# Graph attention on one core: entities loaded twice, eight load buffers, entity sums inside the first group's steps

## The chip, the cores and the metric

One NeuronCore of a Trainium2 chip. Times are device microseconds of one execution; the kernel's time is the median of several runs. TensorE (PE) multiplies matrices into PSUM, VectorE (DVE), ScalarE (ACT) and GpSimd (POOL) work elementwise, SyncE (SP) issues transfers. Each engine runs its own list of instructions in order, and lists meet in semaphores.

## What is computed

4096 items and 4096 entities with 64 features each, and an adjacency `adj` of 4096 x 4096 int32 that holds 0 or 1:

```
scores = (x @ W @ a1)[:, None] + (entity_embs @ W @ a2)[None, :]
e      = where(adj > 0, leaky_relu(scores, 0.2), -9e15)
att    = softmax(e, axis=1)
h      = elu(att @ entity_embs + x)
out    = layernorm(x + h)
```

So each item has one number p, from x, and each entity one number q, from its features; the scores are their sums.

## The kernel before

**Groups and steps.** The 32 tiles of 128 items form five groups of 4, 8, 8, 8 and 4 tiles. A step is one group against one block of 128 entities: 32 steps a group, 160 in all. Two blocks make a pair, four a load.

**The adjacency.** POOL loads it (`load(n)`, L301), 40 loads of four blocks for one group, and the transfer turns int32 into fp8: 256 KB land for a group of four tiles, 512 KB for one of eight. Load n has the buffer n % `RAWS`; with five buffers it waits until TensorE has turned the pairs of load n - 5. Load 7, the last of the first group, is issued in two halves. TensorE turns each pair (`turn_pair`, L776), so that entities lie on partitions, and ScalarE stores the result (`store_pair`, L359) as a mask in a ring of 44 steps.

**Before the first step.** All 16 pairs of the first group are needed at once: `add_hist` (L792) counts, for each item, which of 32 levels of q its entities have; `spread_hist` and `decode(0)` find each item's highest one from it, and `make_row` and `take_row` turn that into a row. The levels need q of all entities: `q_columns`, `q_scale` (VectorE), with `q_highest` and `q_to_all` on TensorE, which stand between the transposes of pair 1 and pair 2. Then `p_columns`, `p_highest` and `find_shift` do the like for p. `p_row` writes p of all items as rows of 512: TensorE transposes them into `acc`, ScalarE (L350) scales them into `pb`. `entity_part` (L705) sums the entities over the blocks, for items without any neighbour; it is first used after step 27.

**A step.** VectorE's `masked` (L618, once a pair) and `exponents` (L625) write into one of five slots of `wts`, ScalarE takes the exponential (`weights`, L372), and TensorE multiplies with the entities and with ones (`weigh`, L826 and L829), three steps behind. TensorE first turns those pairs that step s asks for: the ring is filled ahead, so that the steps 0 to 20 of the first group take up all 16 pairs of the second, and from then on step s asks for pair (s + 44) / 2; pairs 32 and 33 are load 16 and belong to step 22.

```
for j in range(made_by(s - 1), made_by(s)):
    turn_pair(j)
...
if s >= LAG and not (g and b == LAG - 1):
    weigh(*divmod(s - LAG, NB))
```

**The entities** stand in HBM as 128 rows of 32 blocks. `load_entities` (L282) brings them into `ent_sb` in the order of the pairs, in four transfers of 2048-row halves with runs of 256 B, two issued by SP and two by ACT at the start. SP waits for all four before it issues the loads of x.

Of the kernel before, what the change touches and what calls it, by code (L numbers as in the profile page):

```python
# [17 lines left out]
CHUNK = 4  # L18
CHUNKS = STEPS // CHUNK
LATE = NB // CHUNK - 1  # L20
RAWS = 5
RING = 44
SLOTS = 5
XS = 4
# [31 lines left out]
FINISH_AT = {7: 0, 13: 1, 17: 2, 18: 3, 19: 4, 20: 5, 24: 6, 25: 7}  # L56
ROWS = N // 512
CODES_AT = 7


def attention_layernorm(nc, x, adj, ent_blocks, turned_in, weights_in, out):
# [22 lines left out]
    with ctx:  # L84
# [10 lines left out]
        mask = sb("mask", [P, RING // 2, P * T], u16)  # L95
        pb = sb("pb", [P, N], fp32)
        ent_sb = sb("ent_sb", [P, NB, F], fp32)
        x_sb = sb("x_sb", [P, NT, F], fp32)
        wts = sb("wts", [P, SLOTS, P * T], fp32)
        xm = sb("xm", [P, XS // 2, P * T], u16)  # L100
# [11 lines left out]
        above = sb("above", [P, T, CODES], fp32)  # L112
        acc_sb = sb("acc_sb", [P, P * T // 2], fp32)
        wsum_sb = sb("wsum_sb", [P, 2 * P], fp32)
        qcol = sb("qcol", [P, NB], fp32)
        qneg = sb("qneg", [P, NB], fp32)
        place = sb("place", [P, NB], fp32)
# [53 lines left out]
        row_ps = misc[:, :].bitcast(bf16)  # L171

        w_in = sem("w_in")
        ent_in = sem("ent_in")
        adj_in = [sem(f"adj_in{i}") for i in range(RAWS)]
        late_in = sem("late_in")
# [8 lines left out]
        rep_done = sem("rep_done")  # L185
        qcol_step = sem("qcol_step")
        qm_done = sem("qm_done")
        qm_mm = sem("qm_mm")
        q_two_done = sem("q_two_done")
        q_diag_done = sem("q_diag_done")  # L190
# [5 lines left out]
        pcol_step = sem("pcol_step")  # L196
        p_mm = sem("p_mm")
        p_rows = sem("p_rows")
        p_top_done = sem("p_top_done")
        p_top_mm = sem("p_top_mm")  # L200
        p_all_done = sem("p_all_done")
# [82 lines left out]
        @block.sync  # L284
        def _(sp):
            sp.dma_start(w_sb[:, :], weights_in).then_inc(w_in, 16)
            load_entities(sp, 0)
            sp.wait_ge(ent_in, 64)
            for g in range(NG):
                sp.dma_start(x_sb[:, TILE0[g]:TILE0[g] + SIZES[g], :], rows(x, g)).then_inc(x_in, 16)  # L290
            for g in range(NG):
                if g < NG - 1:
                    sp.wait_ge(y_done, g + 1)
                else:
                    sp.wait_ge(last_done, 1)
                sp.dma_start(rows(out, g), y[:, 0:SIZES[g], :]).then_inc(out_done, 16)
            sp.wait_ge(out_done, 16 * NG)
# [41 lines left out]

        @block.scalar  # L340
        def _(act):
            load_entities(act, 1)
            act.wait_ge(const_done, 2)
            act.activation(rstd[:, :], mhalf[:, :], ACT.Exp)

# [89 lines left out]
                    p_row(0)  # L435
            copy_hist(0)
            for c in range(1, ROWS):
                p_row(c)
            act.wait_ge(bias_done, 3)
            for g in range(NG):  # L440
                for b in range(NB):
# [25 lines left out]
        def _(dve):  # L467
# [12 lines left out]
            dve.wait_ge(wa_done, 1)  # L480

            def q_columns():
                dve.wait_ge(ent_in, 64)
                dve.tensor_tensor(ent_wa2[:, :, :], ent_sb[:, :, :], wa_row[:, 1, :].unsqueeze(1).to_broadcast([P, NB, F]),  # L484
                                  ALU.mult).then_inc(qcol_step, 1)
                dve.wait_ge(qcol_step, 1)
                dve.tensor_reduce(qcol[:, :], ent_wa2[:, :, :], AX.X, ALU.add).then_inc(qcol_step, 1)  # L487
                dve.wait_ge(qcol_step, 2)
                dve.tensor_reduce(qm[:, 0:1], qcol[:, :], AX.X, ALU.max).then_inc(qm_done, 1)
                dve.tensor_scalar(qneg[:, :], qcol[:, :], -1.0, None, ALU.mult).then_inc(qcol_step, 1)  # L490
                dve.wait_ge(qcol_step, 3)
                dve.tensor_reduce(qm[:, 1:2], qneg[:, :], AX.X, ALU.max).then_inc(qm_done, 1)  # L492

            def q_scale():

                dve.wait_ge(qm_mm, 1)
                dve.tensor_reduce(q_two[:, :], misc[0:2, 0:P], AX.X, ALU.max).then_inc(q_two_done, 1)
                dve.wait_ge(q_two_done, 1)
                dve.wait_ge(ident_done, 3)
                dve.tensor_scalar(q_diag[:, :], identf[0:2, 0:2], q_two[:, :], None, ALU.mult).then_inc(q_diag_done, 1)  # L500
                dve.wait_ge(qg_mm, 1)
                dve.tensor_copy(qg[:, :], misc[:, P:P + 2]).then_inc(qg_done, 1)
# [12 lines left out]
                dve.tensor_scalar(qrange[:, :], qrange[:, :], 1.0 / CODES, None, ALU.mult).then_inc(q_step, 1)  # L515
                dve.wait_ge(q_step, 5)
                dve.reciprocal(qinv[:, :], qrange[:, :])
                dve.scalar_tensor_tensor(qbase[:, :], qstep[:, :], FLOOR - 127.0, qmin_neg[:, :], ALU.mult,
                                         ALU.subtract).then_inc(q_step, 1)
                dve.wait_ge(q_step, 6)  # L520
                dve.tensor_scalar(key_slope[:, 0:1], qstep[:, :], -1.0, None, ALU.mult)
                dve.tensor_scalar(key_slope[:, 1:2], qstep[:, :], -ALPHA, None, ALU.mult)
                dve.tensor_scalar(place[:, :], qcol[:, :], qmin_neg[:, :], qinv[:, :], ALU.add, ALU.mult).then_inc(q_step, 1)
                dve.wait_ge(q_step, 7)
                dve.wait_ge(iota_done, 1)
                dve.tensor_tensor(offs, place[:, :].unsqueeze(2).to_broadcast([P, NB, CODES]),
                                  steps_k[:, :].unsqueeze(1).to_broadcast([P, NB, CODES]), ALU.subtract).then_inc(offs_done, 1)
                dve.wait_ge(offs_done, 1)
                dve.tensor_scalar(offs, offs, 1.0, None, ALU.min).then_inc(offs_done, 1)
                dve.tensor_scalar(steps_key[:, :], steps_k[:, :], SPAN, None, ALU.mult)  # L530
                for c in range(2):
                    dve.tensor_tensor(stack[:, c, :], identf[:, 2 * Q * c:2 * Q * c + Q], identf[:, 2 * Q * c + Q:2 * Q * c + 2 * Q],
                                      ALU.add).then_inc(stack_done, 1)
# [145 lines left out]
            def finish_last():  # L679
# [19 lines left out]
                for part in (6, 7, 8):  # L699
                    finish(g, part)  # L700

            def entity_part(k):

                f = slice(0, Q) if k == 0 else slice(Q, F)
                dve.tensor_reduce(ent_part[:, f], ent_sb[:, :, f].rearrange("p b f -> p f b"), AX.X, ALU.add).then_inc(part_done, 1)  # L705

            q_columns()
            q_scale()
            p_columns()
            p_highest()  # L710
            find_shift()
            for k in range(2):
                entity_part(k)
            decode(0)
            take_row(0)
            masked(0)
# [1 line left out]
            for g in range(NG):  # L718
                for b in range(NB):
# [3 lines left out]
                    if g + 1 < NG and b == DECODE_AT:  # L723
                        decode(g + 1)
                    exponents(g, b)
                    if s == 2:
                        dve.wait_ge(p_rows, ROWS)
                    if b % 2 == 0 and s + 2 < STEPS:
                        masked(s // 2 + 1)
            finish_last()  # L730
# [2 lines left out]
        def _(pe):  # L733
# [6 lines left out]
            def q_highest():  # L740
                pe.wait_ge(qm_done, 2)
                pe.wait_ge(ident_done, 3)
                pe.matmul(misc[0:2, 0:P], qm[:, :], identf[:, :], start=True, stop=True).then_inc(qm_mm, 1)  # L743

            def q_to_all():
                pe.wait_ge(q_diag_done, 1)
                pe.matmul(misc[:, P:P + 2], onesf[0:2, :], q_diag[:, :], start=True, stop=True).then_inc(qg_mm, 1)

            def p_row(c):

                pe.wait_ge(pcol_step, 2)
                if c >= 2:
                    pe.wait_ge(p_rows, c - 1)
                for t in range(4):
                    ins = pe.transpose(acc[c % 2][:, P * t:P * t + P], pcol[:, 4 * c + t:4 * c + t + 1].to_broadcast([P, P]), identf[:, :])  # L755
                ins.then_inc(p_mm, 1)
# [57 lines left out]
            def weigh(g, b):  # L814
                i = NB * g + b
                pe.wait_ge(w_done, i + 1)
                if i == 0:
                    pe.wait_ge(p_rows, ROWS)
                if b == 0 and g:
                    pe.wait_ge(acc_free, g)  # L820
                part = wts[:, i % SLOTS, :]
# [60 lines left out]
            pe.wait_ge(ident_done, 4)  # L882
            for j in range(GROUP_PAIRS):
                turn_pair(j)
                if j == 1:
                    q_highest()
                    q_to_all()
                if j == 12:
                    p_highest()
                if j == 13:  # L890
                    p_to_all()
                    p_row(0)
                hist_to(min(j - 1, 3 * (j - 9)))
            hist_to(GROUP_PAIRS)
            p_row(1)
            spread_hist(0)
            for c in range(2, 5):
                p_row(c)
            make_row(0)
            for c in range(5, ROWS):  # L900
                p_row(c)
            for g in range(NG):
                for b in range(NB):
# [47 lines left out]
```

## Time and profile before

| | |
|---|---|
| median of 3 runs | 320.8 us (320.23 to 321.33) |
| profiled execution, its time | 320.75 us |
| its span in the trace | 318.7 us |
| busy: TensorE, VectorE, ScalarE, GpSimd | 264.8, 251.4, 233.7, 44.2 us |

The span is cut into 40 slices in some rows below; a digit is the busy share of a slice in tenths. Loads of the adjacency are queue q0, transfers issued by SP are q1, by ACT q10. A share of the DMA engines above 1 is possible, since packets overlap.

### The profile page before, as it was taken

What the parts mean: (1) busy time and instruction counts of PE and PEld (TensorE: products, weight loads), DVE (VectorE), ACT (ScalarE), POOL (GpSimd) and SP (SyncE); (2) the same over time, 40 slices, a digit from 0 to 9 for tenths busy, and PEclk for the clock granted to TensorE, in tenths of its full rate; (3) what the DMA queues carried; (4) which work ended last, traced back from release to release, by engine and by line L of the source; (5) the groups of instructions that cost most, each with busy time, mean ns of one, the idle gap of its engine ahead of it and who ended that gap; (6) DMA issues with size and microseconds to landing.
All of it is one profiled execution on the core that took longest, in us unless ns stands there. A gap on an engine that the chain in (4) does not pass through costs nothing.

```text
span 318.7 us, 8489 instructions
## 1 busy us (share of the span) xinstructions
PE 264.8 (83%) x3612; PEld 134.4 (42%) x3612; DVE 251.4 (79%) x382; ACT 233.7 (73%) x348; POOL 44.2 (14%) x55
## 2 busy tenths in 40 slices
PE   1106889777899999999999999999999987898770
PEld 1005456444575444444444444443443433464350
DVE  1057789534599989999588899998899999799934
ACT  1004269765789898888888989889899787997871
POOL 6004212211111111112100000030000030000201
PEclk9999999989999999999999999999999999999995
DMA  7996999999999999999795566555000000000000
GB/s 90 138 117 138 95 103 106 104 106 105 103 107 104 105 105 105 105 105 80 73 70 38 37 44 48 38 35 66 2 4 2 2 0 2 33 4 3 2 33 16
DMA packets 39652, 20.48 MB, mean 64 GB/s; under 512 B 6016, under 2 KB 38848, under 8 KB 39616
## 3 DMA queue, kind: packets, MB, share of 16 engines
q0 software_dynamic: 33936, 16.78, 66.3%
q1 hardware_dynamic: 3600, 2.66, 3.0%
q10 hardware_dynamic: 2080, 0.52, 0.7%
q8 instruction: 28, 0.46, 0.6%
q14 instruction: 8, 0.07, 0.1%
HBM read 69.24 MB, written 1.05 MB: 221 GB/s over the span
## 4 chain that ended last, share of the span: by engine, by line
PE 53%; DMA 19%; issue 12%; DVE 11%; ACT 3%; POOL 1%; SPq 0%; POOLq 0%; DVEq 0%; ACTq 0%
PE acc L826 26%; DMA raw<-adj_dram 14%; PE acc L829 12%; PE pairs L776 7%; DMA ent_sb<-ent_blocks_dram 5%; PE hist L792 3%; DVE wts L625 2%; DVE xm L618 2%; PE acc L841 1%; ACT wts L372 1%; PE misc L804 1%; DVE wts L484 1%; DVE qcol L487 1%; DVE pcol L540 1%; POOL rstd L316 1%
## 5 line engine op out<-in xcount | busy, mean ns | idle before, releaser
L625 DVE SCALAR_TENSOR_TENSOR wts<-pb,q_bend,xm 128x1024 f32<-128x1024 f32 (+1 forms) x160 | 168.3, 1070 | 32.9 <-PE acc L829 31.9
L372 ACT ACTIVATE wts<-wts,q_bias,unit 128x1024 f32<-128x1024 f32 (+1 forms) x160 | 166.4, 1073 | 12.8 <-DVE wts L625 12.4
L826 PE MATMUL acc<-wts,ent_sb 128*32 128x512 f32 (+1 forms) x1280 | 147.7, 515 | 7.7 <-ACT wts L372 5.6
L829 PE MATMUL acc<-wts,onesf 128*32 128x256 f32 (+1 forms) x1280 | 90.5, 338 | 0.0
L359 ACT COPY mask<-pairs 128x512 int32<-128x512 int32 (+1 forms) x80 | 39.8, 500 | 55.4 <-PE pairs L776 54.7
L829 PEld LDWEIGHTS acc<-wts,onesf 128*32 128x32 f32 x1280 | 44.2, 110 | 67.9 <-issue 56.8
L307 POOL DMA_DIRECT2D raw<-adj_dram x40 | 33.3, 833 | 179.4 <-PE pairs L776 178.5
L776 PE MATMUL pairs<-ident,raw 128*128 128x128 bf16 x512 | 44.4, 233 | 13.0 <-DMA raw<-adj_dram 13.0
L826 PEld LDWEIGHTS acc<-wts,ent_sb 128*32 128x32 f32 x1280 | 35.4, 109 | 28.2 <-ACT wts L372 9.8
L776 PEld LDWEIGHTS pairs<-ident,raw 128*128 128x128 bf16 x512 | 32.0, 104 | 35.5 <-issue 25.9
L618 DVE TENSOR_TENSOR xm<-mask,drow 128x1024 uint16<-128x1024 uint16 (+1 forms) x80 | 46.5, 581 | 0.1
L792 PE MATMUL hist<-mask,codes 128*32 128x512 fp8e3 (+1 forms) x320 | 32.1, 373 | 1.5 <-ACT codes L433 1.5
L316 POOL TENSOR_TENSOR rstd<-var,mhalf 128x8 f32<-128x8 f32 (+1 forms) x5 | 8.8, 1753 | 92.0 <-DVE var L673 92.0
L484 DVE TENSOR_TENSOR wts<-ent_sb,wa_row 128x2048 f32<-128x2048 f32 x1 | 2.3, 2293 | 14.6 <-DMA ent_sb<-ent_blocks_dram 14.6
L792 PEld LDWEIGHTS hist<-mask,codes 128*32 128x32 bf16 x320 | 9.8, 101 | 8.4 <-issue 2.8
L743 PE MATMUL misc<-identf,qm 128*2 128x128 f32 x2 | 0.6, 395 | 14.0 <-DVE qm L492 14.0
L841 PE MATMUL acc<-e,ent_part 128*32 128x512 f32 (+1 forms) x40 | 8.6, 509 | 0.2 <-ACT e L402 0.2
L386 ACT ACTIVATE y<-misc,total 128x64 f32<-128x64 f32 x32 | 7.1, 326 | 0.7 <-PE misc L872 0.7
L392 ACT ACTIVATE y<-y,rstd 128x64 f32<-128x64 f32 x28 | 7.1, 342 | 0.0
L402 ACT ACTIVATE e<-drow,minus_one 128x512 f32<-128x512 bf16 (+1 forms) x10 | 6.3, 628 | 0.5 <-PE acc L845 0.5
L350 ACT ACTIVATE pb<-acc,p_scale 128x512 f32<-128x512 f32 x8 | 5.3, 687 | 1.8 <-PE acc L755 1.8
L743 PEld LDWEIGHTS misc<-identf,qm 128*2 128x2 f32 x2 | 0.1, 82 | 14.3 <-DVE qm L492 14.3
(116 smaller groups left out, 119.3 us busy)
## 6 DMA issues: line engine op xcount, KB each, us to landing
raw<-adj_dram POOLq DMA_DIRECT2D x24, 512.0 KB, 20.1
raw<-adj_dram POOLq DMA_DIRECT2D x15, 256.0 KB, 6.9
x_sb<-x_dram SPq DMA_DIRECT2D x3, 256.0 KB, 5.7
out_dram<-y SPq DMA_DIRECT2D x3, 256.0 KB, 2.0
ent_sb<-ent_blocks_dram ACTq DMA_DIRECT2D x2, 256.0 KB, 8.2
ent_sb<-ent_blocks_dram SPq DMA_DIRECT2D x2, 256.0 KB, 13.8
x_sb<-x_dram SPq DMA_DIRECT2D x2, 128.0 KB, 6.0
raw<-adj_dram POOLq DMA_DIRECT2D x2, 128.0 KB, 7.9
```

The source lines that it names most:

```text
L307: pool.dma_start(raw[:, n % RAWS, 0:SIZES[g], 0:P * first], rows(adj, g)[:, :, P * CHUNK * c:P * (CHUNK * c + first)]).then_inc(adj_in[n % ...
L316: pool.tensor_tensor(rstd[:, 0:n], var[:, 0:n], mhalf[:, 0:n], ALU.pow).then_inc(rstd_done, 1)
L359: act.copy(mask[:, slot(j), 0:n].bitcast(i32), pairs[j % TURNED][:, 0:n].bitcast(i32)).then_inc(mask_done, 1)
L372: act.activation(part, part, ACT.Exp, bias=q_bias[:, b:b + 1], scale=unit[:, :]).then_inc(w_done, 1)
L386: ins = act.activation(y[:, t, :], misc[:, features_at(g, t)], ACT.Copy, scale=total[:, t:t + 1])
L618: dve.tensor_tensor(xm[:, j % (XS // 2), 0:n], mask[:, slot(j), 0:n], drow[:, g % 2, 0:n], ALU.mult).then_inc(x_done, 1)
L625: dve.scalar_tensor_tensor(wts[:, i % SLOTS, 0:n], pb[:, P * TILE0[g]:P * TILE0[g] + n], q_bend[:, b:b + 1], half_of(xm[:, i // 2 % (XS // ...
L776: ins = pe.transpose(pairs[j % TURNED][:, P * t:P * t + P], raw[:, n % RAWS, t, at:at + 2 * P].bitcast(bf16), ident[:, :])
L792: ins = pe.matmul(hist[to:to + Q, 0:n], codes[:, i % NB, :], half_of(mask[:, slot(j), :], fp8, k, n * c, n), start=(pair == 0), stop=(pair ...
L826: pe.matmul(acc[0][to:to + Q, 0:n], ent_sb[:, b, Q * f:Q * f + Q], part[:, n * k:n * k + n], start=(b == 0), stop=(b == NB - 1))
L829: ins = pe.matmul(acc[1][Q * k:Q * k + Q, 0:P * m], onesf[:, 0:Q], part[:, P * t:P * t + P * m], start=(b == 0), stop=(b == NB - 1))
L841: pe.matmul(acc[0][to:to + Q, 0:n], ent_part[:, Q * f:Q * f + Q], none_half(g), start=False, stop=False)
```

## The change

Entities are loaded twice: first contiguously, one transfer, into `ent_nat`, from which q and the sums are made; then in the order of the pairs into `ent_sb`, for the product alone. The second load is issued by SP once load 5 has landed, and the first `weigh` waits for it. The x loads wait for nothing. Since q comes out in the order of `ent_nat`, four small matmuls and a copy bring it into pair order. There are eight load buffers. `q_highest` stands behind pair 3. Three of the eight `p_row` go from ScalarE to VectorE, after `find_shift`, and the two entity sums move from there into steps 8 and 12.

```
-RAWS = 5
+RAWS = 8
+PART_AT = (8, 12)
+ENT_AFTER = 5
+ROWS_EARLY = (1, 2, 3)
         def _(sp):
             sp.dma_start(w_sb[:, :], weights_in).then_inc(w_in, 16)
-            load_entities(sp, 0)
-            sp.wait_ge(ent_in, 64)
+            sp.dma_start(ent_nat[:, :, :], ent_blocks).then_inc(nat_in, 16)
             for g in range(NG):
                 sp.dma_start(x_sb[:, TILE0[g]:TILE0[g] + SIZES[g], :], rows(x, g)).then_inc(x_in, 16)
+            sp.wait_ge(adj_in[ENT_AFTER], 16)
+            for k in range(2):
+                load_entities(sp, k)
...
         def _(act):
-            load_entities(act, 1)
...
             for c in range(1, ROWS):
-                p_row(c)
+                if c not in ROWS_EARLY:
+                    p_row(c)
...
             def q_columns():
-                dve.wait_ge(ent_in, 64)
-                dve.tensor_tensor(ent_wa2[:, :, :], ent_sb[:, :, :], wa_row[:, 1, :].unsqueeze(1).to_broadcast([P, NB, F]),
+                dve.wait_ge(nat_in, 16)
+                dve.tensor_tensor(ent_wa2[:, :, :], ent_nat[:, :, :], wa_row[:, 1, :].unsqueeze(1).to_broadcast([P, NB, F]),
...
+                dve.wait_ge(q_order_mm, 1)
+                dve.tensor_copy(qcol[:, :].rearrange("p (r h) -> p h r", h=2),
+                                acc[1][:, 0:NB].rearrange("p (h r) -> p h r", h=2)).then_inc(q_ordered, 1)
...
+            def p_row(c):
+                dve.wait_ge(p_mm, c + 1)
+                if c == ROWS_EARLY[0]:
+                    dve.wait_ge(bias_done, 3)
+                dve.tensor_scalar(pb[:, 512 * c:512 * c + 512], acc[c % 2][:, :], p_scale[:, :], None,
+                                  ALU.mult).then_inc(p_rows_early, 1)
...
             find_shift()
-            for k in range(2):
-                entity_part(k)
+            for c in ROWS_EARLY:
+                p_row(c)
...
                     exponents(g, b)
+                    if g == 0 and b in PART_AT:
+                        entity_part(PART_AT.index(b))
...
+            def q_order():
+
+                for h in range(2):
+                    for c in range(2):
+                        ins = pe.matmul(acc[1][c * P // 2:(c + 1) * P // 2, 16 * h:16 * h + 16], identf[:, h::2],
+                                        q_nat[:, c::2], start=True, stop=True)
+                ins.then_inc(q_order_mm, 1)
...
                 if i == 0:
-                    pe.wait_ge(p_rows, ROWS)
+                    pe.wait_ge(p_rows, ROWS - len(ROWS_EARLY))
+                    pe.wait_ge(ent_in, 64)
...
                 turn_pair(j)
-                if j == 1:
+                if j == 3:
                     q_highest()
+                    q_order()
                     q_to_all()
-                if j == 12:
+                if j == 11:
                     p_highest()
                 if j == 13:
                     p_to_all()
-                    p_row(0)
+                    for c in range(2):
+                        p_row(c)
+                if j == GROUP_PAIRS - 1:
+                    for c in range(2, 4):
+                        p_row(c)
```

## Rows read from the trace of the kernel before

**Rows 1.** The page: its head and the DMA engines over 40 slices.

```profile
span 318.7 us, 8489 instructions
...
DMA  7996999999999999999795566555000000000000
```

**Rows 2.** Who waited for whom, whole span: us in total, times, longest.

```profile
PE pairs L776 <- DMA raw<-adj_dram: 13.0, 7, 5.1
```

**Rows 3.** The chain that ended last, in order of time: start, us, what.

```profile
37.88 20.05 DMA raw<-adj_dram
...
60.23 23.45 DMA raw<-adj_dram
83.73 0.62 PE pairs L776 x8
```

**Rows 4.** Windows: length, busy PE, PEld, DVE, ACT, POOL, PE clock, DMA share, GB/s.

```profile
49.73:83.73 34.00, 26.85 (x473) 16.37 (x473) 19.04 (x33) 23.59 (x37) 6.73 (x8) 0.95 1.24 105
...
26.00:32.00 6.00, 4.54 (x38) 4.26 (x38) 5.01 (x21) 3.47 (x8) 3.98 (x5) 1.00 0.54 66
...
25.00:26.00 1.00, 0.44 (x2) 0.00 (x0) 0.48 (x2) 0.00 (x0) 0.00 (x0) 1.00 1.08 357
...
69.50:72.90 3.40, 3.40 (x45) 1.94 (x40) 1.32 (x3) 2.77 (x5) 0.88 (x1) 0.50 1.24 103
```

**Rows 5.** Timeline of TensorE: the first weighing.

```profile
49.73 0.64 PE L826 MATMUL acc<-wts,ent_sb 128*32 128x256 f32 x8 [0.59 <-ACT wts L372]
```

**Rows 6.** Groups of instructions, 49.73 to 83.73 us: busy, mean ns, idle before.

```profile
L776 PE MATMUL pairs<-ident,raw 128*128 128x128 bf16 x113 | 9.3, 227 | 7.2 <-DMA raw<-adj_dram 7.2
...
L625 DVE SCALAR_TENSOR_TENSOR wts<-pb,q_bend,xm 128x512 f32<-128x512 f32 x22 | 16.3, 750 | 14.5 <-PE acc L829 14.3
```

**Rows 7.** Timeline of SP's issues.

```profile
1.37 1.36 SPq L282 DMA_DIRECT2D ent_sb<-ent_blocks_dram  x2
19.58 2.26 SPq L290 DMA_DIRECT2D x_sb<-x_dram  x5
```

**Rows 8.** DMA queues, 20 to 23 us: packets, MB, share.

```profile
q0 software_dynamic: 621, 0.31, 124.2%
```

**Rows 9.** DMA queues, 14 to 17 us.

```profile
q0 software_dynamic: 479, 0.24, 93.2%
q1 hardware_dynamic: 451, 0.11, 28.6%
```

**Rows 10.** DMA queues, 3 to 4 us.

```profile
q10 hardware_dynamic: 914, 0.23, 102.0%
```

**Rows 11.** Line 282, the four entity transfers: from issue to landing.

```profile
DMA to landing us min/median/max: 4.1/11.2/17.5
```

**Rows 12.** DMA queues, 4 to 17 us.

```profile
q0 software_dynamic: 1735, 0.86, 83.6%
q1 hardware_dynamic: 1996, 0.51, 27.1%
q10 hardware_dynamic: 1085, 0.27, 9.4%
```

**Rows 13.** Groups of instructions of TensorE, 26.5 to 42 us.

```profile
L776 PE MATMUL pairs<-ident,raw 128*128 128x128 bf16 x56 | 7.1, 311 | 0.7 <-DMA raw<-adj_dram 0.7
```

**Rows 14.** Timeline, several engines, 24 to 50 us.

```profile
39.93 3.71 DVE L705 TENSOR_REDUCE ent_part<-ent_sb 128x32 f32<-128x1024 f32 x2
...
40.75 0.69 ACT L350 ACTIVATE pb<-acc,p_scale 128x512 f32<-128x512 f32 x1
...
24.86 0.59 PE L743 MATMUL misc<-identf,qm 128*2 128x128 f32 x2 [14.01 <-DVE qm L492]
...
42.23 0.39 ACT L366 ACTIVATE acc_sb<-hist 128x256 f32<-128x256 f32 x1 [0.51 <-PE hist L792]
...
48.87 1.51 ACT L372 ACTIVATE wts<-wts,q_bias,unit 128x512 f32<-128x512 f32 x2
```

More of the change, by code:

```diff
@@ L97, in attention_layernorm @@
         ent_sb = sb("ent_sb", [P, NB, F], fp32)
+        ent_nat = sb("ent_nat", [P, NB, F], fp32)
         x_sb = sb("x_sb", [P, NT, F], fp32)
@@ L114, in attention_layernorm @@
         wsum_sb = sb("wsum_sb", [P, 2 * P], fp32)
+        q_nat = sb("q_nat", [P, NB], fp32)
         qcol = sb("qcol", [P, NB], fp32)
@@ L173, in attention_layernorm @@
         w_in = sem("w_in")
+        nat_in = sem("nat_in")
         ent_in = sem("ent_in")
@@ L187, in attention_layernorm @@
         qm_done = sem("qm_done")
+        q_order_mm = sem("q_order_mm")
+        q_ordered = sem("q_ordered")
         qm_mm = sem("qm_mm")
@@ L198, in attention_layernorm @@
         p_rows = sem("p_rows")
+        p_rows_early = sem("p_rows_early")
         p_top_done = sem("p_top_done")
@@ L482, in q_columns @@
             def q_columns():
-                dve.wait_ge(ent_in, 64)
-                dve.tensor_tensor(ent_wa2[:, :, :], ent_sb[:, :, :], wa_row[:, 1, :].unsqueeze(1).to_broadcast([P, NB, F]),
+                dve.wait_ge(nat_in, 16)
+                dve.tensor_tensor(ent_wa2[:, :, :], ent_nat[:, :, :], wa_row[:, 1, :].unsqueeze(1).to_broadcast([P, NB, F]),
                                   ALU.mult).then_inc(qcol_step, 1)
                 dve.wait_ge(qcol_step, 1)
-                dve.tensor_reduce(qcol[:, :], ent_wa2[:, :, :], AX.X, ALU.add).then_inc(qcol_step, 1)
+                dve.tensor_reduce(q_nat[:, :], ent_wa2[:, :, :], AX.X, ALU.add).then_inc(qcol_step, 1)
                 dve.wait_ge(qcol_step, 2)
-                dve.tensor_reduce(qm[:, 0:1], qcol[:, :], AX.X, ALU.max).then_inc(qm_done, 1)
-                dve.tensor_scalar(qneg[:, :], qcol[:, :], -1.0, None, ALU.mult).then_inc(qcol_step, 1)
+                dve.tensor_reduce(qm[:, 0:1], q_nat[:, :], AX.X, ALU.max).then_inc(qm_done, 1)
+                dve.tensor_scalar(qneg[:, :], q_nat[:, :], -1.0, None, ALU.mult).then_inc(qcol_step, 1)
                 dve.wait_ge(qcol_step, 3)
@@ L520, in q_scale @@
                 dve.wait_ge(q_step, 6)
+                dve.wait_ge(q_ordered, 1)
                 dve.tensor_scalar(key_slope[:, 0:1], qstep[:, :], -1.0, None, ALU.mult)
@@ L700, in finish_last @@
                     finish(g, part)
+            def p_row(c):
[4 more added lines that the diff above has]
+                                  ALU.mult).then_inc(p_rows_early, 1)
             def entity_part(k):
                 f = slice(0, Q) if k == 0 else slice(Q, F)
-                dve.tensor_reduce(ent_part[:, f], ent_sb[:, :, f].rearrange("p b f -> p f b"), AX.X, ALU.add).then_inc(part_done, 1)
+                dve.tensor_reduce(ent_part[:, f], ent_nat[:, :, f].rearrange("p b f -> p f b"), AX.X, ALU.add).then_inc(part_done, 1)
             q_columns()
@@ L725, in _ @@
                     exponents(g, b)
+                    if g == 0 and b in PART_AT:
+                        entity_part(PART_AT.index(b))
                     if s == 2:
-                        dve.wait_ge(p_rows, ROWS)
+                        dve.wait_ge(p_rows, ROWS - len(ROWS_EARLY))
                     if b % 2 == 0 and s + 2 < STEPS:
@@ L751, in p_row @@
                 pe.wait_ge(pcol_step, 2)
-                if c >= 2:
-                    pe.wait_ge(p_rows, c - 1)
+                if c - 2 in ROWS_EARLY:
+                    pe.wait_ge(p_rows_early, ROWS_EARLY.index(c - 2) + 1)
+                elif c >= 2:
+                    pe.wait_ge(p_rows, 1 + max(0, c - 2 - ROWS_EARLY[-1]))
                 for t in range(4):
@@ L891, in _ @@
                     p_to_all()
-                    p_row(0)
+                    for c in range(2):
[3 more added lines that the diff above has]
+                        p_row(c)
                 hist_to(min(j - 1, 3 * (j - 9)))
             hist_to(GROUP_PAIRS)
-            p_row(1)
+            p_row(4)
             spread_hist(0)
-            for c in range(2, 5):
-                p_row(c)
+            p_row(5)
             make_row(0)
-            for c in range(5, ROWS):
+            for c in range(6, ROWS):
                 p_row(c)
```

## The prediction

> **What bounds the kernel now.** I began with the page. The span is 318.7 us, the row of the DMA engines is nearly full for the first half [rows 1], and an adjacency of 64 MiB in HBM has to come in. The second view was who waits for whom. TensorE waited 13.0 us for adjacency loads, seven times [rows 2]. The chain of what ended last shows where this decides. It hangs on the load that was issued at 60.23 us and landed 23.45 us later, at 83.68, and TensorE's transposes start at 83.73 [rows 3]. After that moment the chain names no load again: it is TensorE and later VectorE, with nothing in it that the change touches. So the end moves with the moment at which step 22 (the step that needs this load, the seventeenth, number 16) can go on. That moment is the later of two arrivals.
>
> The first arrival is the load stream. Load 11 landed at 37.88 + 20.05 = 57.93, load 16 at 83.68 [rows 3]. That is 25.75 us for five loads, 5.15 us each, with the DMA engines at a share of 1.24 throughout [rows 4]. 1.24 is therefore what full looks like here, and more loads in flight cannot make it faster in that stretch.
>
> The second arrival is TensorE's own work between the first weighing, at 49.73 [rows 5], and 83.73. It is 26.85 us busy in 34.00 [rows 4], and the rest, 7.2 us in five waits, is for loads [rows 6]. So TensorE has about 7 us of slack in which it may start late without moving the end. VectorE idles 14.5 us there, nearly all of it waiting for TensorE [rows 6].
>
> **The change, part by part.** *Eight load buffers.* Load 6 was issued only after the q chain let TensorE go on. In 26 to 32 us the engines ran at 0.54 instead of 1.24 [rows 4], which is 6 x (1.24 - 0.54) / 1.24 = 3.4 us of stream lost. With eight buffers, loads 0 to 7 (the whole first group) need no TensorE, and 8 and 9 need only pairs that are turned ahead of the q chain. The hole closes: -3.4 us. Counting the ramp after the hole as lost too, as the 66 GB/s of that row allow, it could be 3.9.
>
> *The contiguous entity load* is 1.05 MB more. Its nearest row is x at 357 GB/s [rows 4]: 2.9 us. About 1 us of it can run before the adjacency stream starts near 4 us. It is therefore between 1.9 and 2.9; I take 2.4. The x loads only move, from 19.58 to about 2 us, since they no longer stand behind the wait for the entities on SP's queue [rows 7].
>
> *The load in pair order* stays at 4096 packets of 256 B, but moves behind load 5 and onto one queue. Its price in stream time: alone, the adjacency moves 621 packets in 3 us [rows 8]; beside one entity queue 479, while that one moves 451 [rows 9]. So one entity packet costs 142 / 451 = 0.31 adjacency packets, and 4096 cost 1290, at 207 a microsecond 6.2 us. Before, 914 of them went in the microsecond in which the stream had hardly begun [rows 10], so about 3200 were paid for: 4.8 us. The difference is +1.4 us; +1.0 if the stream is slow to start again.
>
> Sum of the stream: -3.4 + 2.4 + 1.4 = +0.4. With the bounds it runs from -3.9 + 1.9 + 1.0 = -1.0 to -3.4 + 2.9 + 1.4 = +0.9. I take 0: load 16 lands at about 83.7 again. The hole is filled, with the very bytes that are added.
>
> *The wait of the first weighing.* TensorE now waits there for the entities in pair order. Load 5 lands at about 4 + 3072 packets / 207 + 2.4 + 2.9 + 1 of landing = 25 us. On SP only the stores of the results stand behind its wait for load 5. Four issues of some 0.65 us each [rows 7] and a first packet 2 us after an issue put the start near 27. At the 150 packets a microsecond that one queue got [rows 9], 4096 packets take 27.3 us. The small packets of load 7 shorten it by about 2; the slowest engine adds 2 to 4, since the old load too had a fringe: in 14 to 17 us its packets came at 150 a microsecond and all but used it up, and yet its last part landed 17.5 us after its issue at 2.0 [rows 7, 11]. It lands at about 55, between 52 and 59. Behind the waiting instruction on TensorE stand all later transposes, so ScalarE's copies and VectorE (five slots) stand as well; the loads do not, since loads 8 to 15 have their buffers by then and are over 40 us of stream.
>
> The old load got through in those 17.5 us because two queues shared it: 3081 entity packets beside 1735 of the adjacency in 13 us [rows 12]. The Trainium skill, "DMA: Bandwidth & Descriptors", section "Issuing engines are not separate DMA queues", says that issuing from several engines saves only issue time. By it the new load would land 17.5 us after its issue, at about 44, and no wait would be left. Rows 9 and 12 speak against it: 237 entity packets a microsecond with two queues most of the time, 150 with one.
>
> From 55, TensorE needs 26.85 us less what the half clock cost it before: 3.40 us at 0.50 [rows 4], so 1.7, leaving 25.1. But it would have idled from about 42 to 55. After the idle time ahead of the first group it was slow: transposes took 311 ns in 26.5 to 42 us [rows 13], 227 after 49.73 [rows 6]; the 311 are those of the half clock, 1.2 GHz, although the granted clock is listed as 1.00 there. One such stretch costs 1.7 us, two 3.4. So step 22 is reached at 55 + 25.1 + 1.7 to 3.4 = 81.8 to 83.5, just ahead of load 16. The Trainium skill's "TensorE: Matmul & The Clock Gate", "Part 1: The HAM clock gate", holds that the throttled state is the default and activity releases it. The durations agree with it. Without any slow stretch, as the listed 1.00 alone would have it, TensorE would reach step 22 at 80.1.
>
> *What is moved or added on the engines.* The two sums of the entities (3.71 us together) leave VectorE's way to decode(0) and three rows of 0.69 us enter it, which ScalarE did before [rows 14]. Nothing comes of it at the end: the first steps are early anyway and then wait for the entities. The sums stand in steps 8 and 12 instead, where the 14.5 us of VectorE's idle time cover them; uncovered they would cost their 3.7 us at most. The reordering of q is four matmuls of 16 columns (two of 128 took 0.59 us [rows 14]) and a copy. They lie on TensorE and VectorE some 15 us before the first group's last load can land, and cost 0 at the end; uncovered about 1 us. The last load of the first group I put at 32 us, so its histogram is done by 34; before, ScalarE copied it at 42.23, and its first weights came at 48.87 [rows 14]. They would come at about 41. This gain of 8 us is real and leads nowhere, because loads and entities hold the steps that follow.
>
> **The rivals.** *Slower: the late entities decide.* The place is the first weighing, the price whatever TensorE lands behind load 16. It decides from an entity landing of 83.7 - 25.1 - 3.4 = 55.2 us on, if the clock takes two slow stretches, and of 56.9 with one. At 57 and two it gives 85.5, +1.8 us: 322.6; at 59, 87.5, +3.8: 324.6. For it speaks the share that one queue got; against it, that small packets might run thicker than in those 3 us. Chance 0.33.
>
> *Faster: the filled hole is worth more than the added bytes.* If the contiguous load mixes with the adjacency at little loss (1.5 us) and the old hole was 3.9, the stream comes at -3.9 + 1.5 + 1.0 = -1.4: 319.4. This needs the entities before 55 too. Chance 0.21.
>
> *The entities come early:* if one queue carries them as fast as two did, in 17.5 us, they land at 44, TensorE waits for loads alone, and the stream decides: -1.0 to +0.9, so 320.8. Rows 9 against rows 12 speak against it; 0.1, which stands within the 0.42 of no change. This is what the Trainium skill's section on issuing engines comes to.
>
> *The change does not do what it says:* the stream could have been held by its buffers all along, and eight of them would then give back the 7.2 us of waits: 313.6. The share of 1.24 from 49.73 to 83.73 speaks against it; 0.04.
>
> **The numbers.** The profiled execution took 320.75 us for its span of 318.7, 2.05 around it; the median of the runs is 320.8, the same for this purpose. The likeliest case, both arrivals within 1 us of the old 83.7, has 0.42 and gives 320.8, with a range of its own from 319.8 to 321.8. A difference under 0.3% (1 us) cannot be told from none here. Faster has 0.21 + 0.04, slower 0.33. Down to 318.6 lies the faster rival (319.4) and a little below it, without the last 0.04; up to 324.0 lies the slower one with all but the latest landings. What is left out on both sides is under 0.2.
>
> **What would show it.** Right: no hole in the DMA share before 60 us; the first weights near 41; TensorE waiting some 10 us at the first weighing, until about 55; load 16 landing between 82.7 and 84.6. Wrong: entities that land before 48, a load 16 earlier than 82, waits of TensorE for loads that vanish after the first weighing, or VectorE's sums showing as a wait of TensorE near steps 9 to 13.

## The result, and the profile after

The changed kernel took 323.86 us (median of four runs, 323.31 to 324.33), the kernel before beside it 320.75: a ratio of 1.0096, with a 95% interval from 1.007 to 1.0122. It is slower, by some 3 us. A later repetition, ten runs, gave 1.0061 (1.0037 to 1.0085). Both medians were inside the stated range, but the forecast was no change.

The page of the changed kernel (span, granted clock of TensorE and share of the DMA engines over 40 slices) answers to [rows 1]. The span is 3.5 us longer, the DMA row has no hole, and ahead of the fall at the very end the clock has two dips, one near 55 us and one near 268.

```profile
span 322.2 us, 8509 instructions
...
PEclk9999985599999999999999999999999997999996
DMA  6999999999999999999995566000000000000000
```

In the kernel before, the clock has one dip, near 71 us, and none near 268:

```profile
PEclk9999999989999999999999999999999999999995
```

The chain that ended last (start, us, what) goes over the entity load in pair order. SP issues its four parts; the first two take 0.64 and 0.68 us, the third stands for 6.72, and the last part lands at 34.38 + 23.99 = 58.37.

```profile
26.20 0.64 SPq L291
...
26.89 0.68 SPq L291
...
27.61 6.72 SPq L291
...
34.38 23.99 DMA ent_sb<-ent_blocks_dram
...
58.51 1.08 PE acc L861 x8
```

The timeline of TensorE: the first weighing after 15.46 us of waiting, with 1.08 us for eight matmuls, where [rows 5] have 0.64; and step 22 at 85.52, without a wait, where [rows 3] have 83.73.

```profile
58.51 1.08 PE L861 MATMUL acc<-wts,ent_sb 128*32 128x256 f32 x8 [15.46 <-DMA ent_sb<-ent_blocks_dram]
...
85.52 0.62 PE L810 MATMUL pairs<-ident,raw 128*128 128x128 bf16 x8
```

Load 16 was there by then: issued at 43.34, it landed 40.8 us later, at 84.1.

```profile
43.34 0.87 POOL L318 DMA_DIRECT2D raw<-adj_dram  x1 [6.43 <-PE pairs L810]
```

```profile
DMA to landing us min/median/max: 40.8/40.8/40.8
```

Windows (columns as in [rows 4]) show that TensorE did not stand for a moment between the landing and step 22: 27.01 us busy in 27.01. They also show both stretches at the half clock, 1.2 GHz.

```profile
46.00:63.07 17.07, 4.57 (x47) 2.78 (x48) 2.12 (x4) 2.65 (x5) 0.00 (x0) 0.50 1.22 113
267.90:271.30 3.40, 3.40 (x22) 1.18 (x18) 3.40 (x5) 2.85 (x3) 0.00 (x0) 0.51 0.02 5
58.51:85.52 27.01, 27.01 (x472) 16.72 (x473) 19.38 (x29) 20.81 (x32) 6.13 (x7) 0.91 1.24 105
```

TensorE waits for VectorE near 264 us in both kernels, in the kernel before for 2.92 us, in the changed one for 2.93. Only in the changed one does half clock follow; the kernel before stays at 1.00:

```profile
264.99 0.40 PE L811 MATMUL misc<-ident,dcol 128*128 128x128 bf16 x4 [2.92 <-DVE dcol L603]
...
262.00:272.00 10.00, 7.08 (x86) 3.34 (x86) 9.79 (x19) 8.00 (x14) 0.63 (x1) 1.00 0.01 2
```

```profile
266.79 0.40 PE L845 MATMUL misc<-ident,dcol 128*128 128x128 bf16 x4 [2.93 <-DVE dcol L618]
```

Where the 3.5 us of the two profiled executions lie, two rows tell: ScalarE copies the histogram of the last group at 256.83 us in the kernel before and at 258.62 in the changed one. Up to there the delay is the 85.52 - 83.73 = 1.79 us of step 22, unchanged over three groups. From there to the end it is 61.87 us before and 63.58 after: another 1.71, which is what 3.4 us at half speed cost.

```profile
256.83 0.36 ACT L366 ACTIVATE acc_sb<-hist 128x256 f32<-128x256 f32 x1
```

```profile
258.62 0.36 ACT L376 ACTIVATE acc_sb<-hist 128x256 f32<-128x256 f32 x1
```

So the theory has two parts: the late entities, with TensorE's slow start behind them (1.8 us), and a late stretch at half clock (1.7 us) that may come or not. The rivals are the added bytes in the load stream, the number of buffers, and the moved and added pieces of work.

Runs of the kernel before that lie over 1.5% above its fastest on the same chip (six of 23 beside the first four experiments, four of 27 beside the next four) are left out of the ratios and intervals below, though not of its medians.

### The profile page after: what moved, and what is told of

It is laid out like the page before. It is cut to its first block, busy times and chain, and to the rows that moved or that the text cites. A ratio compares the mean times of both kernels' runs of the same rounds, so it can differ in the third digit from the quotient of the medians.

```text
span 322.2 us, 8509 instructions
## 1 busy us (share of the span) xinstructions
PE 267.3 (83%) x3620; PEld 135.5 (42%) x3620; DVE 254.0 (79%) x386; ACT 232.5 (72%) x345; POOL 44.9 (14%) x55
## 4 chain that ended last, share of the span: by engine, by line
PE 60%; DMA 14%; issue 12%; DVE 6%; ACT 3%; SPq 2%; POOL 2%; POOLq 0%; DVEq 0%; ACTq 0%
PE acc L861 29%; PE acc L864 14%; PE pairs L810 9%; DMA ent_sb<-ent_blocks_dram 7%; DMA raw<-adj_dram 6%; PE hist L826 4%; SPq L291 2%; DVE xm L633 2%; DVE wts L640 2%; ACT wts L382 2%; PE acc L876 2%; POOL raw L318 1%; PE misc L838 1%; PE acc L880 1%; POOL rstd L327 1%
## 5 line engine op out<-in xcount | busy, mean ns | idle before, releaser
L861 PE MATMUL acc<-wts,ent_sb 128*32 128x512 f32 (+1 forms) x1280 | 148.9, 517 | 22.5 <-DMA ent_sb<-ent_blocks_dram 15.5
L864 PE MATMUL acc<-wts,onesf 128*32 128x256 f32 (+1 forms) x1280 | 92.0, 340 | 0.0
L810 PE MATMUL pairs<-ident,raw 128*128 128x128 bf16 x512 | 45.5, 234 | 14.7 <-DMA raw<-adj_dram 14.7
L826 PE MATMUL hist<-mask,codes 128*32 128x512 fp8e3 (+1 forms) x320 | 31.2, 362 | 0.0
L327 POOL TENSOR_TENSOR rstd<-var,mhalf 128x8 f32<-128x8 f32 (+1 forms) x5 | 9.6, 1926 | 114.4 <-DVE var L688 114.4
L876 PE MATMUL acc<-e,ent_part 128*32 128x512 f32 (+1 forms) x40 | 9.5, 556 | 0.2 <-ACT e L412 0.2
L845 PE MATMUL misc<-ident,dcol 128*128 128x128 bf16 x32 | 2.7, 221 | 4.7 <-DVE dcol L618 4.7
L789 PE MATMUL acc<-identf,pcol 128*128 128x128 f32 x32 | 5.3, 313 | 0.3 <-ACT pb L360 0.3
L880 PE MATMUL acc<-e,share 128*32 128x256 f32 (+1 forms) x40 | 5.5, 357 | 0.0
L432 ACT ACTIVATE acc_sb<-acc 128x512 f32<-128x512 f32 (+1 forms) x5 | 2.5, 508 | 4.1 <-PE acc L864 4.1
```

What stands on the lines that cost most here:

```text
L327: pool.tensor_tensor(rstd[:, 0:n], var[:, 0:n], mhalf[:, 0:n], ALU.pow).then_inc(rstd_done, 1)
L810: ins = pe.transpose(pairs[j % TURNED][:, P * t:P * t + P], raw[:, n % RAWS, t, at:at + 2 * P].bitcast(bf16), ident[:, :])
L826: ins = pe.matmul(hist[to:to + Q, 0:n], codes[:, i % NB, :], half_of(mask[:, slot(j), :], fp8, k, n * c, n), start=(pair == 0), stop=(pair ...
L861: pe.matmul(acc[0][to:to + Q, 0:n], ent_sb[:, b, Q * f:Q * f + Q], part[:, n * k:n * k + n], start=(b == 0), stop=(b == NB - 1))
L864: ins = pe.matmul(acc[1][Q * k:Q * k + Q, 0:P * m], onesf[:, 0:Q], part[:, P * t:P * t + P * m], start=(b == 0), stop=(b == NB - 1))
L876: pe.matmul(acc[0][to:to + Q, 0:n], ent_part[:, Q * f:Q * f + Q], none_half(g), start=False, stop=False)
```

## The experiments

Each ratio is to the kernel before, run beside on the same chip (its medians there: 322.46 for the first four kernels, 321.92 for the next four, 322.39 for the last three; it scatters from 319.1 to 325.5, so medians of different groups are not compared). A fill is work for TensorE, in front of a wait, whose result nobody reads.

| kernel | median us | ratio (95% interval) |
|---|---|---|
| pair-order load over two queues | 321.49 | 0.9972 (0.9936 to 1.0008) |
| no second load | 315.98 | 0.9812 (0.975 to 0.9874) |
| before, eight buffers | 317.89 | 0.988 (0.9823 to 0.9938) |
| changed, five buffers | 322.77 | 1.0038 (1.0005 to 1.007) |
| changed, unaltered | 323.24 | 1.0061 (1.0037 to 1.0085) |
| changed, fill at the wait | 322.96 | 1.0039 (1.0013 to 1.0066) |
| changed, late fill | 322.54 | 1.0012 (0.9988 to 1.0035) |
| before, eight buffers, late fill | 316.92 | 0.9852 (0.9826 to 0.9878) |
| before, late fill | 320.27 | 0.9947 (0.9918 to 0.9976) |
| changed, both fills | 321.25 | 0.9974 (0.9949 to 0.9998) |
| one load, all else of the change, late fill | 316.87 | 0.9834 (0.9794 to 0.9874) |

### The pair-order load over two queues

```
             sp.wait_ge(adj_in[ENT_AFTER], 16)
-            for k in range(2):
-                load_entities(sp, k)
+            load_entities(sp, 0)
...
                 store_pair(j)
+                if j == 11:
+                    act.wait_ge(adj_in[ENT_AFTER], 16)
+                    load_entities(act, 1)
```

> The changed kernel with its pair-order entity load split again over two queues, half issued by SP, half by ACT after pair 11, both once load 5 has landed. Theory (the late entities decide, and they are late because one queue gets one packet for each packet of the adjacency): with two queues the entities get nearer two packets in three, 237 a microsecond as before the change, and land 10 us earlier than the 58.4 us of the changed kernel, at 46 to 49. TensorE then reaches step 22 at 75 to 77 and waits there for load 16, which lands at 84 as in the changed kernel (84.1). So step 22 goes on at 84.1 to 84.6 instead of 85.5, and the time is about 1.2 us under the changed kernel if the late slow-clock stretch near 268 us stays, 321.3 to 322.9, and 2 to 3 us under it if that goes too. Rival (issuing engines do not matter): the load lands at 58 again, step 22 at 85.5, 323.9. Rival (the added bytes decide, not the wait): load 16 lands later than 85 and the time stays at 323.9 although TensorE waits at the first weighing no longer.

The DMA queues of this kernel from 32 to 44 us (packets, MB, share): SP's queue gets as many packets as the adjacency's, and ACT's nearly as many once more.

```profile
q0 software_dynamic: 1629, 0.83, 80.7%
q1 hardware_dynamic: 1625, 0.41, 26.1%
q10 hardware_dynamic: 1558, 0.39, 14.7%
```

In the changed kernel, from 32 to 56 us, one queue gets one for one:

```profile
q0 software_dynamic: 3705, 1.87, 91.5%
q1 hardware_dynamic: 3707, 0.94, 29.7%
```

That is 265 entity packets a microsecond against 154. The first weighing starts at 48.28 instead of 58.51, again at half clock, and step 22 waits for load 16 once more:

```profile
48.28 1.08 PE L863 MATMUL acc<-wts,ent_sb 128*32 128x256 f32 x8 [7.55 <-DMA ent_sb<-ent_blocks_dram]
...
82.77 0.62 PE L812 MATMUL pairs<-ident,raw 128*128 128x128 bf16 x8 [1.21 <-DMA raw<-adj_dram]
```

The theory holds, and the rival that issuing engines do not matter does not hold for this load. Load 16 came 1.4 us earlier than expected, at 82.7, so two queues also cost the stream less. The profile has the late half clock too; the median, 321.49, lies where the theory put it with that stretch. Against the kernel before, 0.9972 is not clear of one: without the late entities the change comes out where the prediction had it, at no change.

### No second load

```
-            sp.wait_ge(adj_in[ENT_AFTER], 16)
-            for k in range(2):
-                load_entities(sp, k)
...
-                    pe.wait_ge(ent_in, 64)
+                    pe.wait_ge(nat_in, 16)
...
-    pe.matmul(acc[0][to:to + Q, 0:n], ent_sb[:, b, Q * f:Q * f + Q], part[...]
+    pe.matmul(acc[0][to:to + Q, 0:n], ent_nat[:, b, Q * f:Q * f + Q], part[...]
```

> The changed kernel without the pair-order load: the product reads the contiguous copy, so entities are weighted in another order than the adjacency's; all instructions but the four transfers and the wait for them stay. Theory: the stream is shorter by the 6.2 us that 4096 small packets cost, load 16 lands at 77.5 to 78.5, TensorE weighs from 43 on and waits for loads up to step 22; the end comes 5.5 to 7.5 us ahead of the changed kernel's 85.5 at step 22: 316 to 318.5. Rival (one of the moved or added pieces costs the time: the reordering of q, the rows on VectorE, the sums in steps 8 and 12): the time stays above 321.

This kernel leaves out the entities in pair order, so it serves for its time alone. In its chain load 16, issued at 43.15, lands at 77.48, and step 22 follows at 77.53.

```profile
43.15 34.33 DMA raw<-adj_dram
...
77.53 0.62 PE L807 MATMUL pairs<-ident,raw 128*128 128x128 bf16 x8 [1.17 <-DMA raw<-adj_dram]
```

That is 6.6 us before the changed kernel's, for a load priced at 6.2; the end is at 315.98, just under the lower edge of what was expected. With the reordering of q, the rows on VectorE and the sums in place, nothing but the second load and the wait for it is left to carry the loss. The late half clock is missing in this profile as well, which helps its time.

### Eight buffers alone

```
-RAWS = 5
+RAWS = 8
```

(in the kernel before)

> The kernel before with eight load buffers and nothing else. Theory: the hole in the stream between 26 and 32 us goes, load 16 lands 3.4 us earlier (2.5 to 3.9), at 80 to 81, and as TensorE had 7 us of waits for loads after its first weighing the end follows: 317 to 318.3. Rival (the buffers are worth nothing, the stream is set by its bytes alone and the hole was an idle time that something else would refill): 320.5 to 321. Rival (a second arrival stands just behind load 16): a gain under 1.5 us.

The window from 26 to 32 us, where [rows 4] show a share of 0.54, is full, and step 22 waits for a load that comes 3.8 us earlier:

```profile
26.00:32.00 6.00, 3.80 (x38) 3.61 (x38) 5.27 (x20) 3.46 (x8) 3.57 (x4) 1.00 1.28 163
```

```profile
79.97 0.62 PE L776 MATMUL pairs<-ident,raw 128*128 128x128 bf16 x8 [1.70 <-DMA raw<-adj_dram]
```

That is 3.76 us, between the 3.4 of the hole and the 3.9 with its ramp. In the runs the ratio of 0.988 makes it 3.9 us. This profile has the late half clock, although no entities are late here (granted clock 0.66 from 260 to 265 us).

### Five buffers in the changed kernel

```
-RAWS = 8
+RAWS = 5
...
-            sp.wait_ge(adj_in[ENT_AFTER], 16)
+            sp.wait_ge(adj_in[ENT_AFTER % RAWS], 16 * (ENT_AFTER // RAWS + 1))
```

> The changed kernel with five load buffers. Theory: with q early, TensorE never stands long enough in front of the first group's loads to let the stream run dry, and while it waits for the entities the loads up to 13 are in flight and last until 69 us; so the buffers change nothing here: 323.2 to 324.5, entities at 58. Rival (the buffers are what the changed kernel lives on, and fewer of them open the hole again): 3 us slower, 326 to 327.5.

The last entities land at 34.27 + 23.92 = 58.19 and the first weighing is at 58.33, as with eight. At 322.77, a little under the 323.2 expected, it is no slower than the changed kernel anywhere. The buffers bring some 4 us to the kernel before and nothing to the changed one, whose early q alone closes the hole.

```profile
34.27 23.92 DMA ent_sb<-ent_blocks_dram
```

### The changed kernel again, and a fill at the wait

> The changed kernel once more, unaltered, as the measure for the kernels that run beside it. Both theories: entities land at 58 to 59, step 22 goes on at 85 to 86, 322.5 to 324.5, 0.3 to 1.2% over the kernel before on the same chip.

It took 323.24 us, and the last entities landed at 58.22, as expected; step 22 came sooner than expected, at 84.60.

```
                     pe.wait_ge(p_rows, ROWS - len(ROWS_EARLY))
+                    for _ in range(240):
+                        pe.matmul(acc[1][:, 0:P], ident[:, :], ident[:, :], start=True, stop=True)
                     pe.wait_ge(ent_in, 64)
```

> The changed kernel with 240 matmuls of 128 columns, whose result nobody reads, in front of the wait for the entities: TensorE is busy for about 13.5 of the 15.5 us for which it stood. Theory (1.8 us of the loss are the late entities, and they cost that much because TensorE starts again at 1.2 GHz): the first weighings after the landing take 0.6 us instead of 1.08, step 22 goes on 1.4 us earlier, at 84.1 to 84.4, where load 16 (84.1) stops it; 1.0 to 1.6 us under the changed kernel beside it. Rival (the start at the low clock is hidden anyway, since the loads decide): no difference, within 0.4 us. Rival (the low clock comes back whatever was done before): granted clock 0.5 after 58 us again, and no difference.

With the fill the first weighing, at 58.31, runs at full clock, and step 22 waits for load 16:

```profile
58.31 0.64 PE L863 MATMUL acc<-wts,ent_sb 128*32 128x256 f32 x8 [2.66 <-DMA ent_sb<-ent_blocks_dram]
...
84.24 0.62 PE L810 MATMUL pairs<-ident,raw 128*128 128x128 bf16 x8 [0.92 <-DMA raw<-adj_dram]
```

The mechanism is as expected, down to 84.24. The gain is not: 0.3 us in the median where 1.0 to 1.6 stood. The unaltered kernel beside it left the half clock at about 61.4 us, not at 63.07, and reached step 22 at 84.60, not 85.52. How much the slow start costs varies, then, from 0.4 to 1.8 us over the 84.24 of the fill, in the profiles of the changed kernel and of its copy with the late fill (86.00, below). The runs with the fill lie in two heaps, 321.0 to 321.5 (three) and 322.7 to 323.7 (nine), whose means are 1.9 us apart. That is near the 1.7 of the late stretch, which the profile (322.87, in the upper heap) has too; that the lower heap lacks it is not shown.

### A fill near the end of the fourth group

```
                     if g + 1 < NG and b == ROW_AT:
+                        if g + 1 == NG - 1:
+                            for _ in range(44):
+                                pe.transpose(pairs[0][:, 0:P], ident[:, :], ident[:, :])
                         make_row(g + 1)
```

> The changed kernel with 44 transposes, whose result nobody reads, in front of the row of the last group, near 264 us, where TensorE stands 2.9 us for VectorE in every kernel so far. Theory (the other 1.7 us of the loss are the stretch of 3.4 us at half clock that follows this idle time in the changed kernel's profile, and not in that of the kernel before): granted clock 1.00 from 262 to 272 us and 1.2 to 1.9 us under the changed kernel beside it, with less spread between runs. Rival (the stretch is an accident of the one profiled execution, and the median does not hold it): the median stays within 0.5 us. Rival (it comes somewhere else): a stretch at 0.5 elsewhere after 100 us, and the same time.

The unaltered kernel in the window from 262 to 272 us, and the one with the fill (2.63 us of transposes, then 0.36 us of waiting instead of 2.92):

```profile
262.00:272.00 10.00, 7.08 (x66) 2.46 (x62) 9.35 (x18) 7.25 (x8) 1.47 (x1) 0.83 0.01 2
```

```profile
262.00:272.00 10.00, 9.64 (x130) 5.22 (x126) 9.79 (x19) 7.37 (x9) 2.60 (x1) 1.00 0.01 2
```

```profile
264.27 2.63 PE L962 MATMUL pairs<-ident 128*128 128x128 bf16 x44
267.27 0.40 PE L845 MATMUL misc<-ident,dcol 128*128 128x128 bf16 x4 [0.36 <-DVE dcol L618]
```

The late stretch is gone, but the median fell by 0.7, not by 1.2 to 1.9, and the scatter stayed (321.2 to 323.3). In this execution TensorE was longer at half clock after the entities, and step 22 came at 86.00. In part this run therefore missed.

> The kernel before with eight load buffers and the same 44 transposes in front of the row of the last group. Theory: load 16 at 80, as with eight buffers alone, and no half clock near 265: 315.8 to 317, 1.2 to 1.9 us under eight buffers alone (317.89) and 3.5 us or more under the kernel before beside it. Rival (eight buffers gave their whole gain and the clock adds nothing): 317.5 to 318.3.

Where no entities are late, the time is the expected one: 316.92, and runs from 316.3 to 317.2 where eight buffers alone gave 316.9 to 319.4. Against those, on another chip, it is 1.0 us, a little less than the 1.2 to 1.9 expected. This version is 1.5% under the kernel before.

### What the change costs when both stretches are filled

> The kernel before with nothing but the 44 transposes in front of the row of the last group. Theory (the kernel before also meets the half clock after that idle time, in some executions and not in others, and this is what its runs scatter by): the scatter falls from 5 us to under 2, the median lies at 320.0 to 321.0, at the level of its undisturbed profile (320.75). Against it stands the changed kernel with the same 44 transposes (322.54): 1.5 to 2.5 us slower, which would be the whole price of the change. Rival (the transposes do nothing for the kernel before): median and scatter as before beside it.

> The changed kernel with both fills: 240 matmuls in front of the wait for the entities and 44 transposes in front of the row of the last group. Theory (the price of the change is the late entities, through TensorE's late and slow start; what is left once TensorE starts at full clock is the load stream, load 16 at 84.2 against 83.7): 0.2 to 0.9 us over the kernel before with the late fill alone, 1 to 2 us under the changed kernel with the late fill alone. Rival (something else in the change costs time in the later groups): more than 1.2 us over the kernel before with the late fill.

The kernel before with the late fill took 320.27 (319.4 to 321.4; beside it the kernel before without it 319.8 to 324.3), which speaks for it that it too meets the half clock in some of its executions; its one profile without the fill does not show it. The changed kernel with both fills took 321.25: 0.98 us over it, a little above the 0.9 expected and under the 1.2 of the rival. Ten of its twelve runs lie from 321.0 to 321.5, two at 322.1. One of these two is the profiled one, and there the half clock came at the entities' landing in spite of the fill, which had ended 2.35 us before. That gap alone does not explain it: with the first fill alone TensorE stood for 2.66 us and started at full clock.

```profile
58.52 0.97 PE L863 MATMUL acc<-wts,ent_sb 128*32 128x256 f32 x8 [2.35 <-DMA ent_sb<-ent_blocks_dram]
...
58.00:64.00 6.00, 5.47 (x76) 3.25 (x80) 1.94 (x4) 2.42 (x4) 0.86 (x1) 0.72 1.24 105
```

### Everything but the second load

```
             sp.dma_start(w_sb[:, :], weights_in).then_inc(w_in, 16)
-            sp.dma_start(ent_nat[:, :, :], ent_blocks).then_inc(nat_in, 16)
+            load_entities(sp, 0)
+            sp.wait_ge(ent_in, 64)
...
-            sp.wait_ge(adj_in[ENT_AFTER], 16)
-            for k in range(2):
-                load_entities(sp, k)
...
         def _(act):
+            load_entities(act, 1)
```

(q and the sums read `ent_sb`, `q_order` and its copy fall away; the late fill is in)

> Everything of the change but the second load: entities come once, in pair order, over two queues at the start, as before; q is made from them and needs no reordering; eight buffers, three rows on VectorE, the sums in steps 8 and 12, the q chain behind pair 3; and the late fill. Theory (the moved pieces cost and bring nothing, since the load stream decides): within 0.5 us of eight buffers with the late fill, 316.4 to 317.4. Rival (the moved pieces were worth something that the second load hid): under 316. Rival (they cost): over 317.8.

316.87 us (316.1 to 317.2), on another chip the same as 316.92 without the moved pieces. Its step 22 waits for load 16 at 80.20, as with eight buffers alone:

```profile
80.20 0.62 PE L805 MATMUL pairs<-ident,raw 128*128 128x128 bf16 x8 [1.30 <-DMA raw<-adj_dram]
```

## Why the prediction was wrong

**Right.** The bound: step 22 goes on at the later of two arrivals, and what is gained ahead of the first weighing leads nowhere (ScalarE's histogram copy came at 37.56, 4.7 us earlier where some 8 stood, and TensorE then waited 15.5 us for the entities). The stream: the sum was +0.4 us, and load 16 landed at 84.1 instead of 83.68. The hole was worth 3.8 us by eight buffers alone, the second load 6.6 where 6.2 stood; and between these two experiments load 16 moves from 79.9 to 77.5, the 2.4 us by which the contiguous load was to be cheaper than the old one (4.8 less 2.4). The moved pieces cost and brought nothing. The rate of one queue: 150 packets a microsecond expected, 154 found. And TensorE's way from the landing to step 22: 25.1 + 1.7 to 3.4 expected, 27.0 found. The Trainium skill's "TensorE: Matmul & The Clock Gate", "Part 1: The HAM clock gate", holds that the throttled state is the default and activity releases it; the trace agrees, with a granted clock of 0.50 from 46.00 to 63.07, through the wait and the first 4.6 us of work. The prediction took transposes of 311 ns for the half clock; at a granted 0.50, from 58.5 to 63 us, the changed kernel's take 310.

**The step that failed** is a term of the wait of the first weighing, the start of the entity load. "It lands at about 55, between 52 and 59": it landed at 58.37, in the part of that range which belonged to the slower rival. The rate was right; the start was not. "Four issues of some 0.65 us each [rows 7] and a first packet 2 us after an issue put the start near 27": SP was released at 26.2, over a microsecond later than reckoned, and the first packets came at 30.2, 4.0 us after the first issue. No run shows 2 us for this load. Why it took 4.0 stays open, but the kernel before already had nearly as much: x, issued there at 19.58, got its first packets at 23.0, 3.4 us later. Nor did the small packets of load 7 shorten the transfer by about 2 us: most of them had passed before the entities began. The changed kernel from 29 to 30 us, with no packet on SP's queue, and then from 30 to 31:

```profile
q0 software_dynamic: 393, 0.10, 144.9%
...
q0 software_dynamic: 258, 0.08, 111.3%
q1 hardware_dynamic: 109, 0.03, 20.6%
```

From 30.2, 4096 packets at 154 a microsecond take until 56.8, and the last ones bring it to 58.4. The four issues took 14.7 us, because the third and fourth stood for over 6 us each; as the first two kept the queue busy, this cost little by itself. From an entity landing of 58.4, the prediction's own formula gives 85.2 to 86.9 for step 22 and so +1.5 to +3.2; it was +1.79. The mechanism stood there as a rival with 0.33; with the start as measured it is the likeliest case.

**What was missing** is the late stretch at half clock. TensorE waits 2.9 us for VectorE near 264 us in both kernels. In the profiles of the changed kernel, of its repetition and of four experiments without the fill, half clock followed; in those of the kernel before and of the one without the second load it did not; in none of the five with the fill. It is worth 1.7 us in the profiled pair. The late entities are not needed for it: one of the four is the kernel before with eight buffers, where none are late, and the kernel before seems to lose by it as well (320.27 with the fill against 322.39 without). Why it comes to one execution and not to another stays open. The four runs of the kernel before that stand beside the result, 320.2 to 321.3, lie low for it: its medians in the later groups were 321.9 to 322.5, and the ratios of the changed kernel and its copy with five buffers there 1.0061 and 1.0038. So part of the 3 us of the result is probably that those four met little of this stretch.

**The price of the change by itself** is best read with the late fill in both: 322.54 against 320.27, but measured on two chips, so about 2 us; with the slow start filled as well, 0.98 us on one chip. By this about half of the price is the slow start. The stream, whose load 16 came 0.4 to 0.5 us later, makes up half of the rest; what the last half microsecond is, no run shows.

## What to carry to other kernels

A load that moves out of the way of one stage has a new deadline: reckon its landing from its release, its queue's share and its issue, and see what the engine that waits for it does meanwhile. If a stream of loads is the bound, count its bytes first: closing the hole with more buffers brought 1.2%, closing it with a second copy of a megabyte brought nothing, and the copy in small packets was the dearer one. Where TensorE stands for some microseconds, its time after the wait is part of the wait's price; idle matmuls in front of it can be cheaper than the clock.

## What the runs showed of the hardware

- Where two queues had work, the DMA engines took as many packets of one as of the other, though their sizes differ: 3705 packets of 512 B beside 3707 of 256 B in 24 us, and with three queues 1629, 1625 and 1558 in 12 us. The same megabyte over two queues got 265 packets a microsecond instead of 154 and landed 10 us earlier. The Trainium skill, "DMA: Bandwidth & Descriptors", "Issuing engines are not separate DMA queues", counts only the issue time as saved; here the share counted more, beside the full queue of the adjacency.
- With two of these transfers of 1024 packets on a queue the issues took about 0.7 us each, on SP and on ACT (1.36 and 1.42 us for two); a third stood for 6.7 us on SP. The first packet came 4.0 us after the issue.
- 44 idle transposes in a wait of 2.9 us took 2.1 us from the median of the kernel before and more than half of its scatter (4.5 to 2.0 us); from the changed kernel's median they took 0.7.
